# A fused decoder layer: three weight loads moved to ScalarE's transfer queue, and the bias scratch without its padding transfer

### What does this kernel compute?

```python
# self-attention, 16 heads of 64, with a relative bias that depends on the token
Q, K, V = X @ Wq + bq, X @ Wk, X @ Wv
R = X @ Wr + br                                  # 10 coefficients per token and head
d = t[:, None] - t[None, :]
extra = einsum('bhtn,ntp->bhtp', R, where(d >= 0, b_nd[:, clip(d)], 0))
W = softmax(Q @ K.T / 8 + where(d >= 0, 0, -1e9) + extra)
x = layernorm(x + (W @ V) @ Wproj + bproj)
# causal cross-attention to ctx, 16 heads of 16
x = layernorm(x + attention(x, ctx) @ Wo.T)
# mixture of 8 experts, the best 2 of each token, gelu, width 128
x = layernorm(x + moe(x))
```

### Which lines change?

The transfers of wproj, xwo_t and bproj are issued by ScalarE at the start of its step -2, ahead of its split of the last value weights, instead of by SyncE. The rows of the bias scratch are 513 elements instead of 640: each store writes 513 elements a row, the last of which is a constant column that GpSimd sets once in the two c_s buffers. The 512 KB transfer that wrote 128 padding columns into the eight scratch blocks is gone, with its waits. The rest renumbers a semaphore.

```diff
--- before.py
+++ after.py
@@ -177,7 +177,7 @@
     GR = LO_ROW + NE
     RW = 4 * NB
     R3 = 3 * RW
-    ROW = 4 * T + T
+    ROW = 4 * T + 1
     assert T == P and E == 2 * P and DQ == 64 and XD == 16 and I == P and NE == 8 and R3 <= P
 
     halves, FIRST, END, table = schedule(NG)
@@ -253,7 +253,7 @@
         at = sb("at", 8 * N2)
         r_f = sb("r_f", N2)
         r_st = [sb(f"r_st{j}", N2, F32R) for j in range(2)]
-        c_s = [sb(f"c_s{j}", 4 * T) for j in range(2)]
+        c_s = [sb(f"c_s{j}", ROW) for j in range(2)]
         bias = [sb(f"bias{j}", 4 * T) for j in range(3)]
         prob = [sb(f"prob{j}", 4 * T) for j in range(2)]
         prob_t = [sb(f"prob_t{j}", 4 * T) for j in range(2)]
@@ -325,7 +325,7 @@
         bias_w = [sem(f"bias_w{k}") for k in range(8)]
         bias_r = [sem(f"bias_r{k}") for k in range(8)]
         ld_const, ld_br, ld_bq, ld_toep = sem("ld_const"), sem("ld_br"), sem("ld_bq"), sem("ld_toep")
-        ld_wp, ld_wo, ld_bproj, pad_w = sem("ld_wp"), sem("ld_wo"), sem("ld_bproj"), sem("pad_w")
+        ld_wp, ld_wo, ld_bproj, pad_set = sem("ld_wp"), sem("ld_wo"), sem("ld_bproj"), sem("pad_set")
         ld_w = [sem(f"ld_w{j}") for j in range(7)]
 
         w_hi, w_lo, w_lo_pool = sem("w_hi"), sem("w_lo"), sem("w_lo_pool")
@@ -477,16 +477,13 @@
             load_w(0)
             sp.dma_start(br_s[0:R3, :], br[:, :]).then_inc(ld_br, 16)
             sp.dma_start(const[:, :], consts[:, :]).then_inc(ld_const, 16)
-            sp.dma_start(c_s[0][0:R3, :], b_diag[:, :]).then_inc(ld_toep, 16)
+            sp.dma_start(c_s[0][0:R3, 0:4 * T], b_diag[:, :]).then_inc(ld_toep, 16)
             load_w(1)
             load_w(2)
             sp.dma_start(bq_s[:, :], bq[:, :]).then_inc(ld_bq, 16)
             load_w(3)
             load_w(4)
 
-            sp.wait_ge(const_pool, 1)
-            sp.dma_start(scratch[:, :].rearrange("k (t w) -> t k w", w=ROW)[:, :, 4 * T:ROW],
-                         prob_t[1][:, 0:T].unsqueeze(1).to_broadcast([P, 8, T])).then_inc(pad_w, 16)
 
             for t in range(FIRST, END):
                 ahead = slot(t + 3)
@@ -496,8 +493,6 @@
                     sp.wait_ge(bias_w[m], 16 * (g + 1))
                     passed(sp, sp_passed)
                     need(sp, masked["A"], 4 * (8 * g + m - 3) + 4)
-                    if g == 0 and m == 0:
-                        sp.wait_ge(pad_w, 16)
                     sp.dma_start(bias[(8 * g + m) % 3][:, :],
                                  scratch[m, T - 1:T - 1 + T * (ROW - 1)].rearrange("(t w) -> t w", w=ROW - 1)[:, 0:4 * T]
                                  ).then_inc(bias_r[m], 16)
@@ -510,8 +505,9 @@
                         sp.wait_ge(ev["C"], 8 * g + n + 1)
                         passed(sp, sp_passed)
                         need(sp, bias_r[n], 16 * g)
-                        sp.dma_start(scratch[n, :].rearrange("(t w) -> t w", w=ROW)[:, 0:4 * T],
-                                     c_s[n % 2][:, :]).then_inc(bias_w[n], 16)
+                        if g == 0 and n == 0:
+                            sp.wait_ge(pad_set, 2)
+                        sp.dma_start(scratch[n, :].rearrange("(t w) -> t w", w=ROW), c_s[n % 2][:, :]).then_inc(bias_w[n], 16)
                     elif what == "LDX":
                         back = before(xn_users, it)
                         if back:
@@ -534,11 +530,6 @@
                         load_raw(raw_users[1])
                 if t == -2:
 
-                    sp.dma_start(wp_s[:, :].rearrange("p (c n) -> p c n", n=E),
-                                 wproj.rearrange("(c p) n -> p c n", p=P)).then_inc(ld_wp, 16)
-                    sp.dma_start(wo_s[:, :].rearrange("p (c n) -> p c n", n=E),
-                                 xwo_t.rearrange("(c p) n -> p c n", p=P)).then_inc(ld_wo, 16)
-                    sp.dma_start(bproj_s[:, :], bproj.rearrange("(a n) -> a n", a=1).to_broadcast([P, E])).then_inc(ld_bproj, 16)
                     load_w(EARLY)
                     load_w(EARLY + 1)
             sp.wait_ge(st_out, 16 * (NG + 1))
@@ -858,7 +849,7 @@
                 elif what == "CONST" and n == 0:
 
                     act.wait_ge(ld_toep, 16)
-                    nc.scalar.activation(toep[0:R3, :], c_s[0][0:R3, :], ACT.Copy).then_inc(const_act, 1)
+                    nc.scalar.activation(toep[0:R3, :], c_s[0][0:R3, 0:4 * T], ACT.Copy).then_inc(const_act, 1)
                     act.wait_ge(ld_const, 16)
                     act.wait_ge(const_act, 1)
                     nc.scalar.activation(y[0:R3, :], toep[0:R3, :].bitcast(F32), ACT.Copy,
@@ -961,6 +952,12 @@
 
             for t in range(FIRST, END):
                 first, second, third = table.get(t, ([], [], []))
+                if t == -2:
+                    act.dma_start(wp_s[:, :].rearrange("p (c n) -> p c n", n=E),
+                                 wproj.rearrange("(c p) n -> p c n", p=P)).then_inc(ld_wp, 16)
+                    act.dma_start(wo_s[:, :].rearrange("p (c n) -> p c n", n=E),
+                                 xwo_t.rearrange("(c p) n -> p c n", p=P)).then_inc(ld_wo, 16)
+                    act.dma_start(bproj_s[:, :], bproj.rearrange("(a n) -> a n", a=1).to_broadcast([P, E])).then_inc(ld_bproj, 16)
                 if t % 2:
                     for it in first:
                         item(it)
@@ -994,7 +991,7 @@
                     return
                 dve.wait_ge(const_act, 2)
                 dve.wait_ge(ld_const, 16)
-                nc.vector.scalar_tensor_tensor(out=toep[0:R3, :], in0=c_s[0][0:R3, :], scalar=pick[0:R3, 5:6], in1=y[0:R3, :],
+                nc.vector.scalar_tensor_tensor(out=toep[0:R3, :], in0=c_s[0][0:R3, 0:4 * T], scalar=pick[0:R3, 5:6], in1=y[0:R3, :],
                                                op0=ALU.mult, op1=ALU.add).then_inc(const_dve, 1)
 
             def free_y(it):
@@ -1057,7 +1054,7 @@
                         dve.wait_ge(bias_w[n - 2], 16 * (g + 1))
                     else:
                         need(dve, bias_w[n + 6], 16 * g)
-                    nc.vector.tensor_tensor(c_s[n % 2][:, :].rearrange("p (h t) -> p h t", h=4),
+                    nc.vector.tensor_tensor(c_s[n % 2][:, 0:4 * T].rearrange("p (h t) -> p h t", h=4),
                                             cmask[:, :].unsqueeze(1).to_broadcast([P, 4, T]),
                                             F[:, :].rearrange("p (h t) -> p h t", h=4), ALU.subtract).then_inc(ev["C"], 1)
                 elif what == "WPN":
@@ -1092,7 +1089,7 @@
                     need(dve, summed["B"], 4 * g)
                     if g == 0:
 
-                        dve.wait_ge(const_pool, 3)
+                        dve.wait_ge(const_pool, 2)
                     for s in range(2):
                         dst = vx[:, s * 512:(s + 1) * 512].rearrange("p (h a d) -> p h a d", a=4, d=XD)[:, :, 0:4:3, :]
                         last = nc.vector.tensor_copy(dst, F[:, s * E:(s + 1) * E].rearrange("p (h a d) -> p h a d", a=2, d=XD))
@@ -1164,7 +1161,7 @@
                                                     ALU.mult).then_inc(gate_chain, 1)
                     need(dve, pe["GT"], g)
                     if g == 0:
-                        dve.wait_ge(const_pool, 2)
+                        dve.wait_ge(const_pool, 1)
                     dve.wait_ge(gate_chain, 4 * g + 2 * n + 2 * k)
                     for d in (0, LO_ROW):
                         nc.vector.tensor_tensor(gate[:, a * GR:b * GR].rearrange("p (s n) -> p s n", s=k)[:, :, d:d + NE],
@@ -1175,7 +1172,7 @@
                     dve.wait_ge(pe["GT"], g + n + 1)
                     need(dve, pe["GB"], 4 * g)
                     if g == 0:
-                        dve.wait_ge(const_pool, 4)
+                        dve.wait_ge(const_pool, 3)
                     nc.vector.tensor_copy(g_t[0:GR, c], F[0:GR, c]).then_inc(gate_copied, 1)
                     dve.wait_ge(gate_copied, g + n + 1)
                     nc.vector.tensor_tensor(g_t[LO_ROW:GR, c], F[LO_ROW:GR, c], g_t[LO_ROW:GR, c].bitcast(F32),
@@ -1260,9 +1257,6 @@
                 if back:
 
                     dve.wait_ge(summed[back[0]], 4 * back[1] + back[2] // 2 + 1)
-                if k == 1:
-
-                    dve.wait_ge(pad_w, 16)
                 nc.vector.tensor_copy(prob_t[k % 2][:, :], TP[:, :]).then_inc(prob_out[kind], 1)
 
             for t in range(FIRST, END):
@@ -1285,7 +1279,8 @@
 
         @block.gpsimd
         def _(pool):
-            nc.gpsimd.memset(prob_t[1][:, 0:T], BIG).then_inc(const_pool, 1)
+            for c in c_s:
+                nc.gpsimd.memset(c[:, 4 * T:ROW], BIG).then_inc(pad_set, 1)
             nc.gpsimd.memset(gate[:, :], 0.0).then_inc(const_pool, 1)
             nc.gpsimd.memset(euler[:, :], EULER).then_inc(euler_set, 1)
             pool.wait_ge(euler_set, 1)
```

### What did one profiled run look like?

The page is one execution under the profiler, slowest core; times in us unless marked ns, Lnnn a source line. Parts: engine busy times, 40 slices in busy tenths (PEclk is TensorE's granted clock), DMA queues, the critical chain, the costliest instruction groups (busy, mean ns, idle before and its releaser), DMA issues.

```text
span 350.6 us, 8486 instructions; the slowest of 8 cores (341.6 to 350.6 us)
## 1 busy us (share of the span) xinstructions
PE 322.0 (92%) x2852; PEld 291.6 (83%) x2852; DVE 236.9 (68%) x978; ACT 201.1 (57%) x690; POOL 123.0 (35%) x136
## 2 busy tenths in 40 slices
PE   1599699999999999999989999999899997979994
PEld 1488589999888898899978999989798986969993
DVE  0667558756866597648856776776767869674775
ACT  0767358846686278556636796286559744671110
POOL 2025242321433235243222335443415535245232
PEclk9999989999999999999999999999999999889999
DMA  6968864756301034142100142132000000000001
GB/s 178 304 196 234 257 179 153 241 130 183 117 3 63 21 102 152 60 122 90 63 3 0 60 124 66 56 120 93 2 2 1 2 3 31 2 0 2 1 2 60
DMA packets 20055, 30.45 MB, mean 87 GB/s; under 512 B 2230, under 2 KB 9910, under 8 KB 20014
## 3 DMA queue, kind: packets, MB, share of 16 engines
q1 hardware_dynamic: 20014, 29.93, 27.9%
HBM read 19.96 MB, written 9.96 MB: 85 GB/s over the span
## 4 chain that ended last, share of the span: by engine, by line
PE 67%; DVE 8%; issue 6%; DMA 6%; ACT 4%; POOL 4%; SPq 2%; POOLq 0%; DVEq 0%; ACTq 0%
PE ps_f L565 9%; PE ps_f L566 8%; PE ps_f L567 8%; PE ps_t L795 8%; PE ps_s L780 7%; PE ps_mo L635 6%; PE ps_mo L621 5%; PE ps_av L818 4%; PE ps_av L824 3%; DMA at<-in_wq 3%; POOL prob L1353 2%; ACT prob L930 2%; PE ps_f L676 2%; PE ps_s L621 2%; DMA bias<-bias_scratch 1%
## 5 line engine op out<-in xcount | busy, mean ns | idle before, releaser
L930 ACT ACTIVATE prob<-prob,low 128x128 f32<-128x128 f32 x256 | 100.3, 393 | 70.0 <-DVE low L1243 69.4
L1353 POOL TENSOR_TENSOR prob<-prob,inv 128x512 f32<-128x512 f32 x64 | 68.0, 1063 | 142.5 <-DVE inv L1252 142.5
L1266 DVE COPY prob_t<-ps_t 128x512 f32<-128x512 f32 x64 | 44.0, 687 | 19.2 <-PE ps_t L795 17.2
L930 ACT ACTIVATION_READ_ACCUMULATOR prob<-prob,low 128x1 f32 x256 | 48.3, 189 | 0.0
L795 PE MATMUL ps_t<-const,prob 128*128 128x128 f32 x256 | 41.7, 287 | 3.8 <-POOL prob L1353 3.1
L1243 DVE CUSTOM_DVE_ANT_0 prob<-ps_s,bias 128x128 f32<-128x128 f32 x128 | 29.3, 285 | 13.9 <-PE ps_s L780 9.7
L795 PEld LDWEIGHTS ps_t<-const,prob 128*128 128x128 f32 x256 | 28.6, 143 | 11.2 <-POOL prob L1353 7.0
L1243 DVE CUSTOM_DVE_ANT_0 prob<-ps_s,const 128x128 f32<-128x128 f32 x128 | 29.5, 286 | 9.0 <-PE ps_s L780 8.8
L635 PE MATMUL ps_mo<-wp_s,at 128*128 128x256 f32 x128 | 29.3, 381 | 0.7 <-ACT at L947 0.7
L635 PEld LDWEIGHTS ps_mo<-wp_s,at 128*128 128x128 f32 x128 | 23.7, 190 | 4.1 <-ACT at L947 0.9
L1060 DVE TENSOR_TENSOR c_s<-const,ps_f 128x512 f32<-128x512 f32 x32 | 21.6, 677 | 5.8 <-PE ps_f L676 4.9
(11 more groups left out here) (192 smaller groups left out, 898.8 us busy)
## 6 DMA issues: line engine op xcount, KB each, us to landing
bias_scratch<-c_s SPq DMA_DIRECT2D x32, 256.0 KB, 2.4
bias<-bias_scratch SPq DMA_DIRECT2D x32, 256.0 KB, 3.2
raw<-in_x_t SPq DMA_DIRECT2D x4, 256.0 KB, 3.1
at<-in_wv SPq DMA_DIRECT2D x2, 512.0 KB, 5.5
wp_s<-in_wproj SPq DMA_DIRECT2D x1, 1024.0 KB, 8.5
raw<-in_ctx_t SPq DMA_DIRECT2D x4, 256.0 KB, 3.1
xn<-in_x SPq DMA_DIRECT2D x4, 256.0 KB, 3.1
x<-in_wfc_t SPq DMA_DIRECT2D x4, 256.0 KB, 3.5
```

The source lines that it names most:

```text
L930: nc.scalar.activation(p[:, h * T:(h + 1) * T], p[:, h * T:(h + 1) * T], ACT.Exp, bias=low[k % 2][:, h:h + 1], scale=-1.0, accum_out=total ...
L1266: nc.vector.tensor_copy(prob_t[k % 2][:, :], TP[:, :]).then_inc(prob_out[kind], 1)
L1353: nc.gpsimd.tensor_tensor(p, p, inv[k % 2][:, :].unsqueeze(2).to_broadcast([P, 4, T]), ALU.mult).then_inc(normed[kind], 1)
```

### What were the times without the change?

| what | before |
|---|---|
| time, median of 3 runs (lowest to highest) | 352.19 us (351.92 to 354.73) |
| profiled execution: time / span of the slowest core (3) | 352.43 us / 350.6 us |
| spans of the 8 cores | 341.6 to 350.6 us |
| TensorE matmul, busy | 322.0 us, 92% |
| VectorE, ScalarE, GpSimd busy | 236.9, 201.1, 123.0 us |
| transfer engines, mean busy share, core 3, 0 to 20 us / 20 to 28 / 28 to 36 / 36 to 40 / 40 to 44 | 0.73 / 0.82 / 0.84 / 0.76 / 0.86 |
| TensorE busy, core 3, in 36 to 40 us / 40 to 44 us / 44 to 52 us | 3.85 / 1.01 / 7.71 us |
| TensorE busy in 40 to 44 us, cores 0 to 7 | 2.34, 1.21, 2.92, 1.01, 3.56, 0.85, 3.14, 0.75 us |
| granted clock, core 3, 40 to 44 us / 44 to 52 us | 1.00 / 0.79 |
| wp_s, wo_s, bproj_s loads: KB, us from issue to landing | 1024, 8.5 / 256, 8.7 / 128, 10.0 |
| padding transfer: KB, us to landing | 512, 10.1 |
| bias scratch store / load, all 32: KB, median us to landing | 256, 2.4 / 256, 3.2 |
| the same, issued at 28 to 34 us: loads | two, 8.9 |

### What did the forecast say?

The prediction took TensorE to bound the kernel, though it runs dry where the first attention slots fill the pipeline. Its sum was 352.2 - 2.8 - 0.8 - 0.3 + 0.5 = 348.8 us, range 346.0 to 351.8.

### Did it help?

The edit cost 5.1% of the run time.

| | before | after |
|---|---|---|
| median | 353.1 us | 371.39 us |
| ratio after / before | | 1.0506, 95% interval 1.0424 to 1.0588 |
| spans of the 8 cores, profiled execution | 341.6 to 350.6 us | 356.7 to 371.2 us |
| mean granted clock of the 8 cores | 0.984 to 0.998 | 0.957 to 0.988 |

The kernel is slower by 5.1%, and all eight cores are. (The 353.1 us includes a run of before taken beside the one after.) An execution now and then falls into a slower state, in which one die shows a lower granted clock, and the ratios in this document leave such executions out.

A forecast was written before the change was run, and what follows sets the result against it.

The forecast's parts named there:

- The bias stores, now 2052 bytes a row: Stores to the bias scratch: their longer rows cost nothing, since later slots load ahead.
- The strongest way to be slower: ScalarE's issues outlast SyncE's, its queue competes for the engines, and unaligned rows stretch every bias store and load: 354.5 us.
- The earlier bias load, minus 2.8 us: At pipeline fill: third slot's bias load leaves 2 to 4 us earlier, removing most of TensorE's 3.3 us wait.
- The clock, minus 0.8 us: For 8 us after TensorE's stall the granted clock was 0.79; keeping some of it saves 0.8 us.
- The padding, minus 0.3 us: Dropping the padding transfer, which ran while the queue had other loads ahead of it, saves 0.3 us.
- ScalarE's issues, plus 0.5 us: Three issues before ScalarE rounds the last value weights leave TensorE a hole of 0 to 1.3 us, taken as 0.5.

The follow-up runs named there:

- the kernels with 2.0 and 2.1%: Kernel before with 513-element stores at a 577-element pitch, ratio 1.0202; kernel before with everything in the bias scratch one element later, ratio 1.0206.

### Why was the prediction wrong?

**The main cause.** The forecast was 348.8 us, the time is 371.39. The missing step was the price of the bias stores. Leaving out the padding transfer meant packing the scratch rows at 513 elements, 2052 bytes. Fifteen rows in sixteen then start off any multiple of 64 bytes, inside the same 64 bytes in which their neighbour ends, and rows of a store are written at the same time (its 128 packets of 84 ns are 10.8 us of work, and it landed in 2.4 us before). With that layout alone, the weight loads left where they were, the kernel took 381.7 us, 7.9% more than before; with the same code as the change and rows of 2112 bytes, a multiple of 64, it took 350.8 us, 1.1% less than before. On the core that was slowest after the change, the stores landed in a median of 6.4 us instead of 2.7, VectorE waited 21.2 us for them instead of 1.7, and TensorE behind it was busy 16.0 us less (8.26 + 7.77) in the first 110 us, at a lower granted clock.

Neither an unaligned start nor packing alone makes the 7.9%. Rows of 2052 bytes with wandering starts and 256 bytes between them cost 2.0%, packed rows of 2112 bytes nothing, rows of 2052 bytes on aligned starts nothing (ratio 1.0001), and contiguous loads from rows of 2112 bytes nothing (350.9 to 353.6 us in three of four runs, beside 354.1). That memory has to merge two writers' parts of one stretch of 64 bytes is a reading that fits all of these; what the memory does was inferred, not seen. One gap and one packed pitch beside 2052 were tried, so the multiple of 64 is one that worked, not a threshold that was found.

**The step that failed, in its words:** "The bias stores, now 2052 bytes a row, I price at nothing since later slots load ahead." The argument looked at the load, which has three steps of slack, and passed over the two c_s buffers, which hold a bias block until it is stored and give a store the time of two blocks. In the first 60 us a store took 3.3 to 4.3 us in the median before, by core, and that fitted; with the packed rows it took 7.8 to 9.5 us, and that did not.

**The strongest way to be slower** named slower issues on ScalarE together with unaligned rows that stretch every store and load, and put the two at 354.5 us. The mechanism was on the list, 17 us too small. A time slower by over 1%, which is what came, had a chance of 0.05.

**The earlier bias load, minus 2.8 us.** The forecast was that the third slot's bias load would leave 2 to 4 us earlier and land sooner, so that TensorE would wait less for r_f, the relative-bias coefficients that ScalarE writes after that slot. That is wrong in its size and in its mechanism. With the three weight loads moved alone, the load went out 1.44 us earlier (31.46 instead of 32.90), since SyncE's next issue of 8 KB took 2.44 us instead of 1.01, and it then took 12.1 us to land instead of 8.9. The mask that it fed began at 43.69 instead of 41.88, and TensorE's wait for r_f on core 3 went from 3.3 to 2.6 us. The transfers shared the same engines with the same bytes, as the forecast itself had noted: what the queue gave, the engines took back. In the whole change the load went out 3.0 us later than before, at 35.90.

**The clock, minus 0.8 us.** Not seen: the granted clock of core 3 from 44 to 52 us, the stretch that the forecast meant, was 0.79 before and 0.79 with the weight loads moved alone.

**The padding, minus 0.3 us.** With the loads moved alone the ratio was 0.9888, with the padding gone as well and rows of 2112 bytes 0.9889. Nothing measurable; the term was harmless.

**ScalarE's issues, plus 0.5 us.** The direction was right, the term too small. In the kernel with the weight loads moved alone, the third issue took 2.40 us, the rounding of the last value weights started at 30.18 instead of 27.05, and TensorE waited 1.7 us for those weights. In the whole change this wait was 0.50 us on core 3, where TensorE came to it later: the matmul that ended it started at 33.66 instead of 30.70.

**What stays open.** The weight loads moved alone gained 1.1% (0.3 to 1.9%), about what was forecast for the change as a whole, though the steps that were to bring it did not; where it comes from was not found. The 2.0% that wandering starts with a gap cost is not divided: a padding transfer that starts 4 bytes late cost 0.95% alone, but it landed after 10.8 to 14.2 us and those of the kernels with 2.0 and 2.1% after 16.0 to 19.6, and in these the first stores ran while the padding beside them was still being written. Why the packed layout costs 7.9% with the weight loads on SyncE and 5.1% with them on ScalarE was not pursued.

### What carries over to other kernels?

When a scratch in DRAM is repacked to save bytes, look first at where each row starts and ends: a pitch that is a multiple of 64 bytes worked here, even though it writes a few useless columns. The 60 bytes more a row, 7.5 KB a store, were worth 20 us. Price a transfer by every wait that hangs on its landing, the reuse of its source buffer among them, and not only by who reads the result; and a load that is taken out of one queue still competes for the same engines from another.

### What did the runs show of the hardware that was not expected?

- A store of 128 rows at a pitch of 2052 bytes, whose packets took 85 ns each in the median, as fast as aligned ones at 84, landed 3.7 us later on the slowest core (6.4 instead of 2.7). The damage showed in the tails, also of other transfers: nine in ten 2048-byte packets were under 371 ns there, and under 236 ns in the same kernel with a pitch of 2112 bytes. The Trainium skill, page "DMA: Bandwidth & Descriptors", section "How a descriptor splits into AXI transactions", says that a transfer starting on a 256-byte boundary goes as whole 256-byte pieces and one leftover; by that rule, as an estimate, a 2052-byte row is eight pieces and a leftover of 4 bytes. The trace agrees that this is cheap as such: with aligned starts a packet took 85 ns in the median, and the ratio was 1.0001.
- A padding transfer of short rows landed later with a shift of 4 bytes. As 512-byte rows on aligned starts it landed after 8.8 to 11.3 us on the eight cores of before; one element later after 16.7 to 19.6 us; as 256-byte unaligned rows, half the bytes, after 16.0 to 17.8 us. The Trainium skill, page "DMA: Bandwidth & Descriptors", section "Specifications", puts the least size for full rate at 512 bytes, with a read-modify-write below it. The runs do not show that rule apart from the start: rows of 508 bytes, also below 512, landed after 10.8 to 14.2 us.
- Issuing is not free on an engine that computes. With the transfer engines 0.8 busy, ScalarE's three issues took 0.43, 0.69 and 2.40 us, the last for the smallest load (128 KB), and it was without arithmetic for 3.05 us.
